# Where the centres of a cluster layer are computed, turned and applied in an eight-core two-layer convolution kernel

**Trace summary.** One profiled execution on the slowest core, in us unless ns is written; L12 is line 12 of the kernel. 1 busy time (PEld: TensorE's weight loads), 2 busy tenths in 40 slices (PEclk: granted clock), 3 DMA queues, 4 the chain that ended last, 5 costly groups with the idle time before them and its releaser, 6 DMA issues.

```text
span 900.0 us, 29083 instructions; the slowest of 8 cores (890.3 to 900.0 us)
## 1 busy us (share of the span) xinstructions
PE 836.7 (93%) x10933; PEld 576.8 (64%) x10933; DVE 656.9 (73%) x2247; ACT 603.9 (67%) x2083; POOL 364.0 (40%) x284
## 2 busy tenths in 40 slices
PE   1898889999999999899998999999998999999987
PEld 1667547677766666676766666567766666666665
DVE  5476678766877788957785779876696787677764
ACT  4162468576677769676675868866776866777675
POOL 4122122476732213455852313437752223443343
PEclk9999999999999999999999999999999999999999
DMA  9015031220314152201305042212024022223241
GB/s 207 5 35 130 12 74 44 60 52 10 90 42 81 32 115 74 59 17 45 84 15 110 17 102 65 71 31 59 21 40 87 17 60 55 60 65 75 45 87 33
DMA packets 59617, 53.65 MB, mean 60 GB/s; under 512 B 10533, under 2 KB 56678, under 8 KB 59478
## 3 DMA queue, kind: packets, MB, share of 16 engines
q1 hardware_dynamic: 58130, 51.08, 26.0%
q10 hardware_dynamic: 1348, 0.71, 0.4%
HBM read 31.56 MB, written 20.28 MB: 58 GB/s over the span
## 4 chain that ended last, share of the span: by engine, by line
PE 74%; DVE 14%; issue 5%; ACT 3%; DMA 2%; POOL 1%; SPq 0%; ACTq 0%; DVEq 0%; POOLq 0%
PE bank L1495 14%; PE bank L1385 9%; PE bank L1463 8%; PE bank L1486 7%; PE bank L1306 6%; PE bank L1308 6%; PE bank L1443 5%; PE bank L1337 4%; PE bank L1277 4%; PE bank L1329 4%; PE bank L1283 2%; DVE msc L922 2%; DVE prob L1189 2%; ACT sq L777 2%; DVE nrm L1113 1%
## 5 line engine op out<-in xcount | busy, mean ns | idle before, releaser
L737 ACT ACTIVATE prob<-msc,nmx 128x196 f32<-128x196 f32 x588 | 263.2, 452 | 25.8 <-DVE nmx L922 24.7
L695 POOL TENSOR_TENSOR prob<-prob,rden 128x784 f32<-128x784 f32 x85 | 127.0, 1494 | 285.9 <-DVE rden L1177 285.9
L922 DVE CUSTOM_DVE_ANT_0 msc<-bank,bmask 128x196 f32<-128x196 f32 x588 | 177.2, 357 | 52.5 <-PE bank L1486 51.1
L1495 PE MATMUL bank<-id_s,prob 128*112 128x128 f32 x1176 | 162.6, 282 | 7.9 <-DVE prob L1189 2.8
L657 POOL TENSOR_TENSOR nrm<-nrm,nhalf 112x16 f32<-112x16 f32 x46 | 133.8, 2924 | 60.7 <-DVE nrm L1113 60.7
L746 ACT ACTIVATE probT<-bank 112x512 f32<-112x512 f32 x211 | 124.5, 590 | 26.6 <-PE bank L1495 26.3
L1495 PEld LDWEIGHTS bank<-id_s,prob 128*112 128x112 f32 x1176 | 125.7, 135 | 23.1 <-issue 7.6
L1385 PE MATMUL bank<-wq,xtok 97*112 97x288 f32 x448 | 121.0, 413 | 0.2 <-ACT cosv L820 0.2
L737 ACT ACTIVATION_READ_ACCUMULATOR prob<-msc,nmx 128x1 f32 x588 | 113.7, 193 | 0.0
L1463 PEld LDWEIGHTS bank<-probT,vring 112*32 112x32 f32 (+1 forms) x4704 | 75.2, 110 | 49.4 <-issue 46.8
L1463 PE MATMUL bank<-probT,vring 112*32 112x64 f32 (+1 forms) x4704 | 99.7, 224 | 4.5 <-DMA vring<-value_map 2.1
(11 more groups left out here) (156 smaller groups left out, 1271.1 us busy)
## 6 DMA issues: line engine op xcount, KB each, us to landing
vring<-value_map SPq DMA_DIRECT2D x256, 73.5 KB
value_map<-vst SPq DMA_DIRECT2D x56, 168.0 KB
out<-xbuf SPq DMA_DIRECT2D x56, 168.0 KB, 2.8
xbuf<-in_x SPq DMA_DIRECT2D x12, 672.0 KB, 6.3
xbuf<-in_x SPq DMA_DIRECT2D x4, 336.0 KB, 7.4
mask_scratch<-in_table SPq DMA_DIRECT2D x48, 1.5 KB
wq<-in_w1t ACTq DMA_DIRECT2D x2, 192.0 KB
mask_scratch<-bmask SPq DMA_DIRECT2D x1, 294.0 KB
```

The lines of the kernel that those rows point to most:

```text
L695: nc.gpsimd.tensor_tensor(four, four, rden[:, k % 2, :, None].broadcast_to([128, 4, NK]), ALU.mult)\
L737: last = nc.scalar.activation(prob[:, n % PROBS, j, 0:NK], msc[:, n % SCORED, j, :], ACT.Exp, bias=nmx[:, n % SCORED, j:j + 1], scale=-1.0 ...
L922: last = nc.vector.tensor_tensor_reduce(out=msc[:, n % SCORED, j, :], in0=psS[2 * (n % 2) + j][:, 0:NK], in1=bmask[:, n % 2, pair, :], sca ...
L1495: last = mm_t(ps[0:KA, 256 * j + 128 * k:256 * j + 128 * k + 128], prob[:, (STEPS * img + d) % PROBS, j, KA * k:KA * k + KA], id_s[:, :])
```

**Old kernel.**

| What | us |
|---|---|
| median of 3 runs | 900.84 |
| lowest and highest run | 896.74, 901.29 |
| profiled execution, its own time | 901.79 |
| span of its slowest core | 900.0 |
| PE busy, all | 836.7 (93%) |
| DVE busy, all | 656.9 (73%) |
| POOL busy, all | 364.0 (40%) |
| share of the chain that ended last: PE, DVE | 74%, 14% |
| one job each, last image: DVE copies of the centres, L1039 and L1040 | 0.41 and 0.34 |
| DVE squares and sums of the centres, L1135 and L1137 | 0.40 and 0.41 |
| POOL power, L666 | 1.62 |
| DVE scaling of the centres, L1109 | 0.41 |
| DVE spreading of the turned centres, L1046 x8 | 0.72 |
| DVE columns of `wq`, L1054 x4 | 0.60 |

**Computes.**

```python
def reference(x, ...):                       # x: 32 x 192 x 56 x 56, float32
    # layer 0: clustering of the pixels of each fold around 4 centres per head
    x = x + _L0_conv_ref(_gn(x), ...)
    # layer 1: 7x7 neighbourhood attention, 6 heads of 32
    x = x + _L1_conv_ref(_gn(x), ...)

def _L0_conv_ref(x, ...):
    val, xq = conv1x1(x, Wv, bv), conv1x1(x, W1, b1)      # then split into 8 heads and 2x2 folds
    centers = adaptive_pool(xq)                           # 2x2 means of each fold
    cn = centers / jnp.clip(jnp.linalg.norm(centers, axis=-1, keepdims=True), EPS)
    xn = xf / jnp.clip(jnp.linalg.norm(xf, axis=-1, keepdims=True), EPS)
    sim = jax.nn.sigmoid(beta + alpha * jnp.einsum('bmc,bnc->bmn', cn, xn))
    sim = sim * one_hot(argmax(sim, axis=1))
    agg = (jnp.einsum('bmn,bnc->bmc', sim, vf) + center_values) / (mask.sum(-1) + 1.0)
    return conv1x1(jnp.einsum('bmn,bmc->bnc', sim, agg), W2, b2)
```

**Change tried.** The job "centres" moves from the end of the list of superstep 8 to the head of that of superstep 9, "spread" from the end of 9 to the head of 10, and "pixels" from the head of 10 to its end. The squares and sums of the centres move on VectorE from after the jobs of superstep 8 to after those of 9, and the scaling from ahead of the jobs of 9 to ahead of those of 10. On GpSimd the power is taken at superstep 9, after both first chunks, where it stood between them at superstep 8.

```diff
-    put(CENTRE, 2, "centres")
-    put(CENTRE + 1, 2, "spread")
-    put(CENTRE + 2, 0, "pixels")
+    put(CENTRE + 1, 0, "centres")
+    put(CENTRE + 2, 0, "spread")
+    put(CENTRE + 2, 2, "pixels")
...
-            def centres_and_chunks(img):
+            def first_chunks(img):
 
                 if img == 1:
                     pool.wait_ge(s_rows.sem, 5)
                 if img:
                     chunk(img, 0)
+                    chunk(img, 1)
+
+            def invert_centres(img):
                 pool.wait_ge(s_cn2.sem, s_cn2.at(img, 1))
                 nc.gpsimd.tensor_tensor(rcn[:, :], cn2[:, :], nhalf[0:16, 0:HEADS0], ALU.pow).then_inc(s_crt.sem, 1)
-                if img:
-                    chunk(img, 1)
...
                 if lay and lay[1] == CENTRE:
-                    centres_and_chunks(lay[0])
+                    first_chunks(lay[0])
+                if lay and lay[1] == CENTRE + 1:
+                    invert_centres(lay[0])
...
-                if k == CENTRE + 1:
+                if k == CENTRE + 2:
                     dve.wait_ge(s_crt.sem, s_crt.at(img, 1))
...
-                if k == CENTRE:
+                if k == CENTRE + 1:
                     dve.wait_ge(s_cent.sem, s_cent.at(img, 1))
                     nc.vector.tensor_tensor(csq[:, :], cent[:, :], cent[:, :], ALU.mult).then_inc(s_csq.sem, 1)
```

**Forecast.** PE was taken to carry the end, with DVE counting where PE waits for it. Per image 3.0 us added against 1.9 taken, 1.1 to 1.5 net, 3 to 4.5 over three images, gave 904.3 us, range 899.5 to 908.5.

**After the run.** New time over old: 1.0177, so slower.

The kernel after takes 914.32 us (median of 4 runs, 911.99 to 916.87) where the kernel before takes 899.50 (median of 4, 896.74 to 901.29): ratio 1.0177, 95% interval 1.0149 to 1.0205. It is 14.8 us slower, more than three times the loss that was forecast. All medians and ratios in this document are of fast runs, those in which no die was held back by a lower clock, and a ratio is estimated by itself, so that it is not exactly the quotient of two medians.

What follows compares the result with a forecast made beforehand.

Steps and rivals of the forecast that it cites:

- the loss that was forecast: Cluster layers of images 2 to 4: 1.1 to 1.5 us lost per image, 3 to 4.5 us over three images.
- TensorE's wait for the pooled sums in superstep 8 and for the scaled centres in superstep 9 would go, 1.9 us per image: Supersteps 8 and 9, images 2 to 4: PE's waits of 0.89 and 0.99 us vanish, together 1.9 us per image.
- VectorE would start superstep 10's maxima 7.6 us after the start of superstep 9, and TensorE be at the turning after 6.9: Head of superstep 10: PE free at 577.60, maxima of 10 near 585.2, PE at the turning at 584.5.
- Maxima, reciprocal, copy and a scaling of 0.41 us, then the turning, after a wait of about 3 us: Superstep 10: 1.80 us of VectorE work plus scaling give scaled centres at 587.4; PE waits about 3 us.
- 3 us added against 1.9 taken, superstep 11 starting 14.2 us after superstep 9: Supersteps 8 to 10: net loss 1.1 to 1.5 us per image; superstep 11 starts near 591.8, not 590.48.
- GpSimd's power and division would still fit before they are needed: GpSimd, cluster layers of images 2 to 4: power and division still finish in time; no cost was given.
- TensorE would not recover the loss later: After superstep 10: PE has little idle time in which to recover, so three images lose 3 to 4.5 us.
- The strongest way to the other side: Superstep 10: VectorE's earlier start cuts its lag, new wait about 1 us, 1.9 us stay saved, 898 us; faster chance 0.07.

**Why the prediction was wrong.**

Main cause: the change puts the turning of the centres at the head of superstep 10, where TensorE arrives well before VectorE has scaled the centres. TensorE stands there for 4.3 us in each of images 2 to 4, and then does the next matmuls at 1.2 GHz. Of each wait 3.1 us come from the order of the jobs and 1.24 from GpSimd's division beside the scaling; the clock behind it costs another 2.6 us a time, the largest part of the loss (7.7 of 15.2 us over the three images on one core). Superstep 10, from one start of the scores to the next, went from 5.86 to about 13.2 us, superstep 8 from about 6.5 to 4.28, and the kernel from 899.5 to 914.3 us.

- **TensorE's wait for the pooled sums in superstep 8 and for the scaled centres in superstep 9 would go, 1.9 us per image.** Right. In the kernel after, superstep 8 is 2.0 to 2.4 us shorter and superstep 9, now with the centres and without the turning, stayed at 4.91.
- **VectorE would start superstep 10's maxima 7.6 us after the start of superstep 9, and TensorE be at the turning after 6.9.** Nearly right: 7.86 and 7.12 us.
- **Maxima, reciprocal, copy and a scaling of 0.41 us, then the turning, after a wait of about 3 us.** Wrong by the scaling, which took 1.65 us. It reads two operands from SBUF beside GpSimd's division of the probabilities, which started 0.11 us earlier. In superstep 9, where the scaling stood before, VectorE does the division itself; in superstep 10 GpSimd does it. With the division held until the scaling was done, the scaling took 0.40 us, the wait 3.09 and the kernel 908.1 us. The prediction had checked that GpSimd's power and division were in time, and not what the division does to VectorE. The page "SBUF — State Buffer" of the Trainium skill, section "Who interferes with whom", says that a VectorE instruction with two SBUF inputs and a GpSimd instruction that reads SBUF take turns, the later one waiting for the whole of the earlier. By that rule the scaling would begin at the division's end, 594.88 in the last image, and with its 0.41 us end at 595.29; it ended at 595.16, so the trace agrees within 0.13 us.
- **3 us added against 1.9 taken, superstep 11 starting 14.2 us after superstep 9.** Wrong, and this is the largest term that failed: it kept the matmuls behind the wait at the durations that they had in the kernel before, and pairs of them took up to 1.86 us for 0.92. Measured were 18.1 us. With the wait filled by 24 unused transposes, and nothing in front of the turning made quicker, superstep 10 fell to 10.54 us at a granted clock of 1.00 and the kernel took 906.2 us. With the transposes and the later division together, superstep 11 started 14.2 us after superstep 9, and the kernel took 900.0 us where the kernel before took 898.3. The page "TensorE: Matmul & The Clock Gate" of the Trainium skill, section "What's actually happening", says that an idle TensorE drops to half clock and has to be busy again before it returns to full; the granted clock of 0.61 behind the wait agrees.
- **GpSimd's power and division would still fit before they are needed.** Right for the power, which ended at 592.02 in the last image, before the scaling asked for it at 593.51. What the step left out is what they stand in front of and beside: the division made the scaling long, and the power, which waits for VectorE's sums, stands ahead of a band of the attention's input. In the kernel after the longer wait hid this. With the turning moved to the end of superstep 10, TensorE waited 1.91 us for that band, and the kernel took 907.0 us.
- **TensorE would not recover the loss later.** Right: supersteps 8 to 10 grew by 15.5 us as a mean of the cores, and the whole span by 15.8.

The terms, as sums over the three images on core 3 and each taken from one run against the next: the bare order of jobs +3.7 us (supersteps 8 to 10 take 18.48 us with the wait filled and the division held back, against 17.1 to 17.4 before), which is the 3 to 4.5 us of the forecast; the drawn-out scaling +3.7 (superstep 10 at 10.54 us at full clock with the filled wait alone, against 9.30 with the later division too); the clock +7.7 (13.45, 12.71 and 13.19 in the kernel after against those 10.54). The forecast put the second and the third term at nothing. The strongest way to the other side that the prediction named, a wait of only 1 us, did not come about: VectorE needed 7.1 us from the maxima of superstep 9 to those of 10 (584.57 to 591.71), where 6.9 were added up.

None of the orders with the later centres was faster than the kernel before. With the turning at the end of superstep 10, the band ahead of the power and the division held back, the three supersteps took 17.5 us, still 0.1 to 0.4 more than before, and the kernel 904.4.

**What to carry to other kernels.**

When a job moves to the head of a stage, look at where its input's engine stands in that stage: here VectorE starts each stage later than TensorE, and what waits for its work at the head of TensorE's list makes TensorE wait. At the end of the list the wait went down to 1.3 us, but the kernel was still 904.4 us or more. Look too at what else stands behind the job on every engine's queue, as the band behind GpSimd's power. Price a new wait of TensorE by its length and by the work behind it at half clock; waits of 4.3 us cost another 1.7 to 3.2 us here. And when an operation of VectorE with two SBUF inputs moves, look at what GpSimd does at that moment.

**What the runs showed of the hardware.**

- The scaling took 1.65 us where it began 0.11 us into GpSimd's division, 1.35 where it began 0.41 us into it (587.60 beside a division of 587.19 to 588.68, with GpSimd's band ahead of the power), and 0.40 without. In the first two it ended 0.28 and 0.27 us after the division: the duration in the profile holds the wait.
- It can be GpSimd that pays. In the kernel before, the scaling took 0.41 us (583.87) beside GpSimd's first chunks (582.98 to 586.12); four chunk instructions took 3.15 us there and 2.07 earlier in the same superstep (577.78). The whole difference is the first of the four, 1.62 us for 0.53, beside VectorE's division (582.99) and the scaling. What decides which engine pays was not tried.
- The same wait does not always cost the clock: with 3.1 us of waiting it held in 3 of 24 cases. It can also fall behind a shorter one. With the turning at the end of superstep 10 its waits were only 1.9 and 1.3 us long, with 3.5 us of work between, and superstep 10 was still 1.7 us longer in 14 of 24 cases. With GpSimd's band ahead of the power as well, the waits of superstep 10 were 0.5, 0.5 and 1.6 us, and the clock fell in or behind the last of them, so that superstep 11 was slow in 19 of 24. In one of the 14 cases the timeline shows the fall right behind the first wait:

```profile
375.17 0.99 PE L1309 MATMUL bank<-xmain,qk_s 128*128 128x448 f32 x2 [1.90 <-POOL xmain L475]
375.99 1.60 PE L1311 MATMUL bank<-xtail,qk_s 128*128 128x448 f32 x2
377.39 1.70 PE L1332 MATMUL bank<-ochan,pt_s 128*128 128x448 f32 x2
```
